# Three PSUM banks for one undivided G group, and a reordered start, in a two-layer interaction kernel

**Profile.** One profiled execution on the slowest core, in us unless ns is written; L12 is line 12 of the kernel. 1 busy time (PEld: TensorE's weight loads), 2 busy tenths in 40 slices (PEclk: granted clock), 3 DMA queues, 4 the chain that ended last, 5 costly groups with the idle time before them and its releaser, 6 DMA issues.

```text
span 89.1 us, 1411 instructions; the slowest of 8 cores (86.2 to 89.1 us)
## 1 busy us (share of the span) xinstructions
PE 81.0 (91%) x438; PEld 59.8 (67%) x438; DVE 65.0 (73%) x92; ACT 60.9 (68%) x108; POOL 46.4 (52%) x42
## 2 busy tenths in 40 slices
PE   3949999739999998999999999999999999999960
PEld 3626334128757667687686776776776899999950
DVE  4235936989970999995999995995179969789700
ACT  5028354596909988978977986966995967677210
POOL 6050696799791799969858759632501730000000
PEclk9999999995799999999999999999999999999998
DMA  0879999999999999999999996011000010000001
GB/s 22 203 115 174 264 223 325 310 267 264 353 254 297 393 354 256 300 280 238 275 358 299 318 298 178 19 34 40 0 0 0 7 58 0 0 0 0 0 0 59
DMA packets 8252, 15.23 MB, mean 171 GB/s; under 512 B 1306, under 2 KB 3304, under 8 KB 8246
## 3 DMA queue, kind: packets, MB, share of 16 engines
q1 hardware_dynamic: 8246, 15.16, 60.2%
HBM read 14.89 MB, written 0.26 MB: 170 GB/s over the span
## 4 chain that ended last, share of the span: by engine, by line
PE 60%; DVE 11%; DMA 9%; issue 6%; SPq 5%; ACT 5%; DVEq 0%; ACTq 0%
PE acc L458 10%; DMA xo<-xop_dram 9%; PE pg L499 8%; PE acc L460 8%; PE acc L459 8%; PE acc L554 4%; PE acc L553 4%; PE acc L552 4%; PE turn L472 4%; DVE fl L752 3%; ACT fh L589 3%; DVE fp L746 2%; DVE gr L771 2%; PE acc L534 2%; PE acc L540 2%
## 5 line engine op out<-in xcount | busy, mean ns | idle before, releaser
L862 POOL TENSOR_TENSOR fl<-fs,fh 128x512 fp32r<-128x512 f32 x14 | 18.0, 1290 | 9.1 <-ACT fh L589 9.0
L458 PE MATMUL acc<-fh,w0h 128*128 128x512 f32 x42 | 19.0, 452 | 2.1 <-ACT x L615 1.9
L849 POOL TENSOR_TENSOR fs<-xo 128x512 f32<-128x512 f32 x14 | 17.9, 1282 | 1.6 <-DMA xo<-xop_dram 1.6
L752 DVE TENSOR_TENSOR fl<-fp,fh 128x512 fp32r<-128x512 f32 x21 | 14.3, 682 | 4.7 <-ACT fh L589 4.4
L460 PE MATMUL acc<-fl,w0h 128*128 128x512 f32 x42 | 17.0, 405 | 0.0
L459 PE MATMUL acc<-fh,w0l 128*128 128x512 f32 x42 | 17.0, 404 | 0.0
L746 DVE TENSOR_TENSOR fp<-xl,xo 128x512 f32<-128x512 f32 x21 | 14.1, 692 | 2.9 <-DMA xo<-xop_dram 2.6
L589 ACT ACTIVATE fh<-fp 128x512 fp32r<-128x512 f32 x21 | 12.6, 600 | 4.3 <-DVE fp L746 4.3
L458 PEld LDWEIGHTS acc<-fh,w0h 128*128 128x128 f32 x42 | 8.3, 198 | 6.1 <-ACT x L615 3.7
L499 PE MATMUL pg<-xbd,x1t 64*128 64x160 f32 x112 | 11.8, 321 | 0.4 <-DVE gr L771 0.4
L499 PEld LDWEIGHTS pg<-xbd,x1t 64*128 64x128 f32 x112 | 8.4, 186 | 5.3 <-issue 4.9
(11 more groups left out here) (78 smaller groups left out, 135.1 us busy)
## 6 DMA issues: line engine op xcount, KB each, us to landing
xo<-xop_dram SPq DMA_DIRECT2D x21, 256.0 KB, 7.7
xo<-xop_dram SPq DMA_DIRECT2D x7, 512.0 KB, 8.9
w1s<-w_dram SPq DMA_DIRECT2D x5, 448.0 KB, 7.6
xbd<-xd_dram SPq DMA_DIRECT2D x32, 40.0 KB, 6.8
xp<-xpairs_dram SPq DMA_DIRECT2D x4, 128.0 KB, 8.4
gr<-w0a_dram SPq DMA_DIRECT2D x1, 256.0 KB, 5.2
gr<-w0b_dram SPq DMA_DIRECT2D x1, 256.0 KB, 6.5
w1s<-w_dram SPq DMA_DIRECT2D x1, 256.0 KB, 8.8
```

The costliest lines, as they stand in the source:

```text
L458: nc.tensor.matmul(acc[:, :], w0h[:, t, :], fh[:, s, t, :], start=t == MAIN[0], stop=False)
L752: nc.vector.tensor_tensor(fl[:, g % 2, t, :], f_at(g, t), fh[:, g % 2, t, :], ALU.subtract)\
L849: nc.gpsimd.tensor_tensor(f_at(g, t), xo[:, g % XD, i, :], xo[:, g % XD, j, :], ALU.mult)\
L862: nc.gpsimd.tensor_tensor(fl[:, g % 2, t, :], f_at(g, t), fh[:, g % 2, t, :], ALU.subtract)\
```

**Old kernel.**

- time, median of 3 (lowest to highest): 92.43 us (91.68 to 92.71)
- profiled execution: 92.02 us, span 89.1 us on its slowest core
- spans of its cores: 86.2 to 89.1 us
- busy: PE, DVE, ACT, POOL: 81.0, 65.0, 60.9, 46.4 us
- main matmuls, lines 458 to 460: 19.0 + 17.0 + 17.0 us, 42 each
- G matmuls, line 499: 11.8 us, 112
- DVE copy of half a G, line 771: 818 ns each
- chain that ended last: PE 60%, DVE 11%, DMA 9%, issue 6%, ACT 5%

**Reference program.**

```python
x0 = xk = x                                   # (2048, 39, 16)
for W in (W0, W1):                            # (1, 39*39, 128), (1, 39*128, 128)
    Wr = W.reshape(39, xk.shape[1], 128)
    xk = einsum('bid,bjd,ijh->bhd', x0, xk, Wr)
    outs.append(xk)
return sum(concatenate(outs, axis=1), axis=-1)    # (2048, 256)
```

**Change tried.** G of a group is made in one go, in three banks of one tensor `pg`, instead of in two halves. Of the eight lanes of a group (a quarter and a half each) bank A holds three, bank B three and bank C two; ACT copies out A and C, DVE copies out B. The bank `turn` goes: the transposes are written into bank C, and those of the last group into a bank of `fp`. The transposes now come after the third main tile of a group (for group 1 after the first). The sum with W1 starts in three steps instead of two. At the start the stack is loaded ahead of the picks, `WARM` goes from 7 to 9, the second part of group 1's x is loaded two places later, four matmuls on zeros go in between groups 0 and 1, and x1 of group 0, its squares and one split of W0 move ahead in the orders of ACT and DVE. The host puts rows within a group in another order.

```diff
@@ -62,9 +62,14 @@
 RING = NT * GC // (ROWS * NB)
 
 G_UNITS = ((0, 0, ROWS // 2), (0, ROWS // 2, ROWS), *((c, 0, ROWS) for c in range(1, CHUNKS)))
-EARLY = GB * (NG - 2)
-EARLY_ROWS = 4
-WARM = 7
+EARLY = ((0, 2, GB * (NG - 2)), (2, 5, GB * (NG - 1)))
+EARLY_ROWS = 5
+BANK_A, BANK_B, BANK_C = range(3)
+
+
+LANES = {BANK_A: ((0, 0), (1, 0), (2, 0)), BANK_B: ((1, 1), (2, 1), (3, 1)), BANK_C: ((0, 1), (3, 0))}
+WARM = 9
+BRIDGE = 4
 
 STACK = 2 * M
 UNPACKED = (0, 2, 1, 3)
@@ -188,8 +193,7 @@
         out2 = sb("out2", [P, NB])
         idn = sb("idn", [P, P])
         acc = ps("acc", [P, GC])
-        turn = ps("turn", [P, GC])
-        pg = ps("pg", [P, 2, GC])
+        pg = ps("pg", [P, 3, GC])
         xl = ps("xl", [P, 2, GC])
         fp = ps("fp", [P, 2, GC])
         fin = acc[:, 0:NB]
@@ -202,7 +206,7 @@
         sq0 = w1s[0:LO_ROW, NT * GC // H:(NT + 1) * GC // H, :].rearrange("p r h -> p (r h)")
         w0fa, w0fb = (w1s[:, (NT + 1) * GC // H + 2 * k:(NT + 1) * GC // H + 2 * (k + 1), :] for k in range(2))
 
-        picked_at = [xl[:, 0, :], pg[:, 0, :], pg[:, 1, :], turn[:, :], fp[:, 0, :]]
+        picked_at = [xl[:, 0, :], pg[:, 0, :], pg[:, 1, :], pg[:, 2, :], fp[:, 0, :]]
 
         pick_in = sem("pick_in")
         stack_in = sem("stack_in")
@@ -313,20 +317,27 @@
             start = chunk_rows(c).start
             return gr[:, start + first:start + end, :], *(part[:, first:end, :] for part in g_split(c))
 
-        def g_bank(g, p):
-
-            return {(NG - 2, 1): fp, (NG - 1, 0): xl}.get((g, p), pg)
-
-        def g_quarters(g, p):
-            return g_bank(g, p)[:, :, 0:BQ * MI].rearrange("p k (b i) -> p i k b", b=BQ)
-
-        def g_rows(g, p):
-            first = GB * g + 2 * BQ * p
-            return gr[:, :, first:first + 2 * BQ].rearrange("p i (k b) -> p i k b", k=2)
+        def turn_at(g):
+
+            return fp[:, 0, :] if g == NG - 1 else pg[:, BANK_C, :]
+
+        def g_bank(g, bank):
+
+            if g == NG - 1:
+                return (xl[:, 0, :], xl[:, 1, :], fp[:, 1, :])[bank]
+            return pg[:, bank, :]
+
+        def g_lanes(g, bank):
+            n = BH * len(LANES[bank])
+            return g_bank(g, bank)[:, 0:n * MI].rearrange("p (n i) -> p i n", n=n)
+
+        def g_rows(g, bank):
+            first = GB * g + BH * sum(len(LANES[k]) for k in range(bank))
+            return gr[:, :, first:first + BH * len(LANES[bank])]
 
         def wait_g(eng):
 
-            eng.wait_ge(g_out, NG)
+            eng.wait_ge(g_out, 2 * NG)
             eng.wait_ge(g_out_dve, NG)
 
         block = ctx.enter_context(nc.Block())
@@ -368,14 +379,14 @@
                     sp.dma_start(xbd[rows, g % XB, b % BH:b % BH + 2, :, :].rearrange("p b q i -> p (b q i)"),
                                  xd[g][rows].rearrange("p b q i -> p (b q i)")).then_inc(xbd_in[g % XB], 16)
 
+            sp.dma_start(xst[:, :], xstack).then_inc(stack_in, 16)
             sp.dma_start(pick8[:, :, :], pick).then_inc(pick_in, 16)
-            sp.dma_start(xst[:, :], xstack).then_inc(stack_in, 16)
             load_w0(0)
             load_w0(1)
             load_x(1, 0)
-            load_x(1, 1)
             load_pair(0)
             load_w0_full(0)
+            load_x(1, 1)
             load_x(1, 2)
             load_x(1, 3)
             sp.dma_start(idn[:, :], ident).then_inc(ident_in, 16)
@@ -465,37 +476,38 @@
                 pe.wait_ge(x1_ready, g + 1)
                 if g == 0:
                     pe.wait_ge(ident_in, 16)
+                elif g == NG - 1:
+
+                    wait_low(pe, NG - 1, BANKED[1])
                 else:
 
                     pe.wait_ge(x1t_ready, g)
+                    pe.wait_ge(g_out, 2 * g)
                 for q in range(NQ):
-                    last = nc.tensor.transpose(turn[:, q * H:(q + 1) * H], x1[:, g % 2, q * P:(q + 1) * P],
+                    last = nc.tensor.transpose(turn_at(g)[:, q * H:(q + 1) * H], x1[:, g % 2, q * P:(q + 1) * P],
                                                idn[:, :])
                 last.then_inc(turned, 1)
 
-            def g_pair(g, p):
-
-                if p == 0:
-
-                    pe.wait_ge(x1t_ready, g + 1)
-                    pe.wait_ge(xbd_in[g % XB], (BQ // 2) * in_slot(g, XB))
-                if (g, p) == (NG - 2, 1):
-
-                    wait_low(pe, NG - 1, BANKED[-1])
-                elif (g, p) == (NG - 1, 0):
-
-                    wait_low(pe, NG - 1, IN_PLACE)
-                elif p == 1:
-                    pe.wait_ge(g_out, g + 1 if g < NG - 1 else NG - 1)
-                    if g == NG - 1:
-                        pe.wait_ge(g_out_dve, NG - 2)
+            def g_group(g):
+
+                pe.wait_ge(x1t_ready, g + 1)
+                pe.wait_ge(xbd_in[g % XB], (BQ // 2) * in_slot(g, XB))
+                if g == NG - 1:
+
+                    wait_low(pe, g, BANKED[-1])
+                    wait_low(pe, g, IN_PLACE)
                 elif g:
+                    pe.wait_ge(g_out, 2 * g)
                     pe.wait_ge(g_out_dve, g)
-                for j in range(2):
-                    q = 2 * p + j
+                for q in range(NQ):
                     for k in range(2):
                         rows = slice(HALF * k, HALF * (k + 1))
-                        o = g_bank(g, p)[:, k, BH * MI * j:BH * MI * (j + 1)].rearrange("p (b i) -> p b i", b=BH)
+                        bank = next(n for n, lanes in LANES.items() if (q, k) in lanes)
+                        first = BH * MI * LANES[bank].index((q, k))
+                        if bank == BANK_C and first:
+
+                            pe.wait_ge(g_done, NQ * g + 1)
+                        o = g_bank(g, bank)[:, first:first + BH * MI].rearrange("p (b i) -> p b i", b=BH)
                         last = nc.tensor.matmul(o, x1t[rows, g % 2, q, :], xbd[rows, g % XB, :, q, :],
                                                 start=True, stop=True)
                     last.then_inc(g_done, 1)
@@ -508,34 +520,38 @@
             for k in range(OPERANDS):
                 nc.tensor.matmul(picked_at[k], picks[:, k, :], xs[:, :], start=True, stop=True).then_inc(picked, 1)
             for g in range(NG):
+                if g == 1:
+
+                    for _ in range(BRIDGE):
+                        nc.tensor.matmul(pg[:, BANK_B, :], zeros[:, 0:H], zeros[:, :], start=True, stop=True)
                 if g >= 2:
-                    g_pair(g - 2, 0)
+                    g_group(g - 2)
                 order = MAIN if g else FIRST
-                main(g, order[0])
-                if g:
-                    fill_turn(g - 1)
-                main(g, order[1])
-                main(g, order[2])
-                if g >= 2:
-                    g_pair(g - 2, 1)
-                for t in order[3:]:
+                for k, t in enumerate(order):
                     main(g, t)
-            g_pair(NG - 2, 0)
+                    if g and k == (2 if g > 1 else 0):
+                        fill_turn(g - 1)
+            g_group(NG - 2)
             fill_turn(NG - 1)
-            g_pair(NG - 2, 1)
-            g_pair(NG - 1, 0)
-            g_pair(NG - 1, 1)
 
             pe.wait_ge(w1_in, 16 * W1_PIECES)
-            pe.wait_ge(g_out, NG - 2)
+            pe.wait_ge(g_out, 2 * (NG - 2))
             pe.wait_ge(g_out_dve, NG - 2)
-            early, late = slice(0, EARLY), slice(EARLY, NB)
-            for i in range(EARLY_ROWS):
-                nc.tensor.matmul(fin[:, early], w1s[:, i, :], gr[:, i, early], start=i == 0, stop=False)
+            for n, (first_row, end_row, cols) in enumerate(EARLY):
+                if n:
+                    g_group(NG - 1)
+                    pe.wait_ge(g_out, 2 * (NG - 1))
+                    pe.wait_ge(g_out_dve, NG - 1)
+                    head = slice(EARLY[0][2], cols)
+                    nc.tensor.matmul(fin[:, head], w1s[:, 0, :], gr[:, 0, head], start=False, stop=False)
+                for i in range(first_row, end_row):
+                    nc.tensor.matmul(fin[:, 0:cols], w1s[:, i, :], gr[:, i, 0:cols], start=i == 0, stop=False)
 
             wait_g(pe)
-            for i in range(EARLY_ROWS):
-                nc.tensor.matmul(fin[:, late], w1s[:, i, :], gr[:, i, late], start=False, stop=False)
+            for first_row, end_row, cols in EARLY:
+                for i in range(first_row, end_row):
+                    rest = slice(cols if i else EARLY[-1][2], NB)
+                    nc.tensor.matmul(fin[:, rest], w1s[:, i, :], gr[:, i, rest], start=False, stop=False)
             for i in range(EARLY_ROWS, WHOLE):
                 nc.tensor.matmul(fin, w1s[:, i, :], gr[:, i, :], start=False, stop=False)
             for u, (c, first, end) in enumerate(G_UNITS):
@@ -619,13 +635,15 @@
                 act.wait_ge(turned, g + 1)
                 if g >= 2:
                     act.wait_ge(g_done, NQ * (g - 1))
```

(24 more changed lines are left out.)

**Predicted.** PE was taken to bound the kernel nearly throughout, with DVE and the DMA queues close behind. Start 1.4 plus undivided G 1.2 minus 0.7 for copies and sum gave 1.9 us gained: 90.5 us, range 88.6 to 92.6.

**Effect.** The kernel now needs 4.1% less time.

The kernel after takes 88.64 us (median of four runs, 88.18 to 88.85), the kernel before 92.46 us: a ratio of 0.959, 95% interval 0.952 to 0.966. That is 3.8 us less. The profiled execution took 88.85 us, with a span of 85.5 us on its slowest core.

The account below looks back on a forecast made before the run.

Parts of the forecast that it names:

- PE bounds the kernel where the change acts: From 30 to 40 us PE is busy 9.77 us, DVE 9.81, and the DMA share is 0.99.
- The earlier copy: Ahead of group 1, PE idles 1.92 us until ACT copies group 0's x1; copying earlier saves about 1.5 us.
- The low clock: From 20 to 25 us PE runs at granted clock 0.66, costing 1.7 us; zeros filling the remaining wait should keep 2.4 GHz.
- 1.8 us of that are given back: Around DVE's group 3 products, an early PE meets tiles not ready, DMA share 1.06; 1.8 us of the start's gain lost.
- The transfer that was named: The transfer for which DVE's products of group 3 wait at 25.81 us, expected to hold back part of the start's gain.
- The sum for the start: Start of the kernel: about 3.2 us from wait and clock, less 1.8 us given back, leaves 1.4 us gained.
- The undivided G saves 1.2 us: Steady part: one G group for two halves spares PE two changes of shape in each of six groups, about 1.2 us.
- ACT's longer copies and the three-step sum cost 0.7: ACT copies some 0.4 us more per group, W1's short matmuls add about 0.5 us; 0.7 us counted lost.
- The gaps around a second half: The last main matmul before a G half starts 0.33 us ahead of it, some 0.1 us more than inside a run.
- The strongest way to the other side: Transposes wait for ACT, some 0.5 us late in six groups; with the longer end, 93.6 us; slower by over 1%: 0.14.

**Why the prediction was right, and where it was too small.**

**The main cause.** In the kernel before, PE stood idle for 1.4 to 2.1 us on every core until ACT copied x1 of group 0, and on six of eight cores its clock then fell to 1.2 GHz for a while (0.66 to 0.89 granted from 20 to 25 us). The time is that of the slowest core, and in each of the 13 executions of the kernel before beside the experiments that core has a mean granted clock of 0.94 to 0.98. The change removes both, the wait and the fall. Moving the copy and what feeds it, and nothing else, took the kernel from 92.25 to 90.44 us. Filling the same wait with matmuls on zeros, the copy no earlier, took it to 90.79 us, with a granted clock of 1.00 from 16 us on, on all cores. The undivided G group and the three-step sum on top of the moved copy gave 89.62 us, and the early stack, the longer warm-up and the four zeros on top of that 88.64 us. As steps that is 1.8, 0.8 and 1.0 us. The order in which they are added matters: the start without the G groups measured only 90.21 and 90.90 us, and the G groups and the sum on the old start 91.77 us (six runs, 90.03 to 92.71).

- *PE bounds the kernel where the change acts, with DVE and the DMA queues close behind.* Right. With PE's losses gone, its share of the chain that ended last went from 60% to 40%, DVE's from 11% to 17%, and transfers and their issue from 14% to 22%.
- *The earlier copy takes about 1.5 us off the wait of 1.92 us.* Right in kind, too large. PE's timeline of the slowest core, first of the kernel before: the last matmuls of group 0, and the first of group 2.

```profile
16.22 1.09 PE L433 MATMUL acc<-w1s 64*128 64x512 f32 x2
...
27.39 0.50 PE L458 MATMUL acc<-fh,w0h 128*128 128x512 f32 x1
```

  Then of the kernel after: the last matmuls of group 0, the zeros, and the first of group 1.

```profile
13.60 1.12 PE L444 MATMUL acc<-w1s 64*128 64x512 f32 x2
14.65 1.21 PE L526 MATMUL pg<-zeros 128*128 128x512 f32 x4
15.70 0.40 PE L469 MATMUL acc<-fh,w0h 128*128 128x512 f32 x1
```

  ACT now copies x1 right behind the last matmul of group 0 (14.72, copy at 14.76 us), before 1.27 us behind it. From the end of group 0 to the first matmul of group 1 PE takes 0.98 us, most of it the zeros, before 1.92: 0.94 us are gained.
- *The low clock costs 1.7 us.* Right. From the first matmul of group 1 (19.23 us) to the first of group 2 the slowest core before takes 8.16 us. A core before whose clock stayed at 1.00 (core 1) takes 6.60:

```profile
17.91 0.50 PE L458 MATMUL acc<-fh,w0h 128*128 128x512 f32 x1 [1.40 <-ACT x L615]
...
24.51 0.50 PE L458 MATMUL acc<-fh,w0h 128*128 128x512 f32 x1
```

  So the fall cost 1.56 us.
- *1.8 us of that are given back, to transfers and to tiles that are not ready.* Right in kind, and near in size on the slowest core, but at another place: PE waits 1.64 us for ACT's copy of x1 of group 1 (0 to 1.6 us on the other cores). In the kernel after, that copy stands behind a product of POOL that waited for its transfer:

```profile
20.82 1.27 POOL L867 TENSOR_TENSOR fs<-xo 128x512 f32<-128x512 f32 x1 [0.90 <-DMA xo<-xop_dram]
...
22.12 0.63 ACT L605 ACTIVATE fh<-fs 128x512 fp32r<-128x512 f32 x1 [1.20 <-POOL fs L867]
...
23.88 1.29 DVE L764 TENSOR_TENSOR fp<-xl,xo 128x512 f32<-128x512 f32 x2
```

  The transfer that was named did not hold DVE up: the last line is the first two products of group 3, which start at 23.88 us without a wait, where before the second waited until 25.81 us.
- *The sum for the start: 1.5 + 1.7 - 1.8 = 1.4 us.* This is the step that failed, since it has no term for group 0 itself. The same three terms measured 0.94 + 1.56 - 1.64 = 0.9 us, and 0.36 us more go ahead of group 2, where eight more G matmuls now stand (15.70 to 24.30 us is 8.60 us, against 6.60 and the wait of 1.64). But group 0's last matmul ended 2.59 us earlier (17.31 to 14.72 us), so that group 2 starts 3.09 us earlier (27.39 to 24.30 us). On the slowest core before, PE had begun group 0 at half speed. Its weight loads there, one to a pass of 512 columns:

```profile
11.83 0.34 PEld L451 LDWEIGHTS acc<-w1s,gr 128*128 128x128 f32 x1 [0.52 <-issue]
12.68 0.34 PEld L451 LDWEIGHTS acc<-w1s,gr 128*128 128x128 f32 x1 [0.52 <-issue]
13.37 0.19 PEld L451 LDWEIGHTS acc<-w1s,gr 128*128 128x128 f32 x1 [0.35 <-issue]
13.80 0.19 PEld L451 LDWEIGHTS acc<-w1s,gr 128*128 128x128 f32 x1 [0.24 <-issue]
```

  They stand 0.85 us apart up to 12.68 us and 0.43 us behind 13.37. PE's timeline of the kernel after, the same matmuls:

```profile
7.60 1.96 PE L462 MATMUL acc<-w1s,gr 128*128 128x512 f32 x4
```

  Four passes take 1.96 us from their first start to their last end, so they run at full speed some 6 us sooner; they also start 0.69 us sooner (7.60 for 8.29 us). The Trainium skill's page "TensorE: Matmul & The Clock Gate" (What's actually happening) says that "the default state is throttled, and activity releases the throttle"; these two traces agree: with nine zeros and the picked x right behind them PE had no gap over 0.1 us from 1.46 to 9.56 us, where before it stood 1.20 us ahead of the picked x. That this gap kept PE slow is not shown: on cores 3, 5 and 6 of the kernel before, behind gaps of 0.5 to 1.5 us, the picked x ran at full speed (two matmuls in 0.63 us, on the slowest core 1.05).

  The 2.59 us are those of the slowest core, the one that was latest in group 0; on the mean of the eight cores group 0 ends 1.18 us earlier. That fits the runs: with the old order of the first two loads, seven zeros and none between the groups the kernel after takes 89.62 us, 1.0 us more.
- *The undivided G saves 1.2 us, and ACT's longer copies and the three-step sum cost 0.7.* The net was right, 0.46 us between the second and the last copy, and both halves were off. Where no new wait comes in, a group now takes 6.32 us from copy to copy (50.61 to 56.93), before 6.72: 0.4 us, twice the forecast. The gaps around a second half, which the forecast counted, give half of that; the other 0.2 us lies inside G, whose 16 matmuls take 1.29 us where the two halves took 0.74 to 0.76 each. New delays take most of it back: PE waits 0.83 and 0.41 us for DVE's copy of G (0.4 us in all before) and 0.62 us for ACT's, and ACT copies the last x1 0.81 us behind its last matmul (62.85 + 0.40 us), since pieces of W1 stand ahead of it. What the three-step sum with W1 costs by itself is not shown: the end, in which it stands beside the last two groups' G, takes 21.4 us from the last copy on, before 21.5.
- *The strongest way to the other side, the transposes waiting for ACT to empty bank C in six groups.* The wait exists, 0.62 us once and not six times. In the other groups ACT had emptied the bank in time (58.88 + 0.45 us in the last of them, transposes at 60.33).
- *90.5 us, 88.6 to 92.6.* The time of 88.64 us lies 0.04 us inside the low edge, which is luck: the gain of 3.8 us was twice the forecast of 1.9. Of the 1.9 us that it is larger the start has 1.7 (3.1 instead of 1.4). Group 0, which the sum left out, gave 2.59 us there on the slowest core; without it the start would have gained less than forecast.

**What stays open.** With zeros in the place of the extra G matmuls the clock stayed up, but the time of 90.41 us was not clearly better than that of the start without them. So that the whole G group is needed to cover the moved wait is argued from the clock rows, not shown in the time. The moved copy, squares, split and load were only run together, and so were the early stack, the longer warm-up and the four zeros.

**What to carry to other kernels.**

When the clock of PE falls, look for the wait just ahead of it, and for the instruction on the releasing engine that could come earlier in its order; a row of matmuls on zeros is a cheap test of what the fall costs by itself. On a kernel of eight cores look at every core's clock, since the slowest one sets the time and a fall that hits most cores is paid every time. When an early wait is taken away, look for where it turns up next: here it moved on by one group, and without the G groups the clock of three cores fell there. Add to the sum the work ahead of the wait as well: whether it runs at full speed decides when the wait begins.

**What the runs showed of the hardware.**

- A wait does not always bring the clock down. In the kernel before, waits of 1.4 and 2.1 us left it at 1.00 on two cores, and it fell behind waits of 1.5 and 1.9 us on the six others. With the whole new start but the old G groups it fell behind waits of 2.3, 1.9 and 2.0 us, and not behind another of 2.0 us.
- The granted clock in the rows can read 1.00 while PE runs at half speed. From 9 to 12 us the slowest core of the kernel before shows 1.00, and its passes of 512 columns stand 0.85 us apart, twice the 0.43 us of the same passes from 13.4 us on. At the start of a trace go by the distance of the matmuls. The stretch of that core, with the granted clock as its third number from the end:

```profile
9.00:12.00 3.00, 3.00 (x5) 1.18 (x4) 2.17 (x3) 1.38 (x4) 2.38 (x2) 1.00 0.96 238
```
